# Attention and routing passes of a graph network: ScalarE's list reordered, TensorE's maxima ahead of its query products, key buffers cleared one by one

## The diff under test

In attention GpSimd no longer waits at the start for all clears: VectorE clears the first key buffer, raises `cleared`, then clears the other three, each with its own increment, and GpSimd waits for each buffer's clear before it first fills it. TensorE makes the transposes of the step ahead and then the maxima of the step behind ahead of the first half of the query products. ScalarE's register load moves from the end of its list to before its wait on `fell`. In routing ScalarE first does the edge parts and one-hot rows of the step ahead, then the register load, and only then waits for `fell`; the weights' exponential moves behind the copy to `to_node`.

```diff
 # attend, gpsimd
-                pool.wait_ge(cleared, 1)
                 def body(st):
                     n, r = st.n(), st.slot()
+                    if isinstance(st.i, int) and st.i == 0:
+                        pool.wait_ge(cleared, r + 1)
 # attend, vector
+                V.memset(kv[0][:], 0.0)
                 for r in range(R):
-                    V.memset(kv[r][:], 0.0)
                     V.memset(mn[r][:], 0.0)
                     V.memset(acc[r][:], 0.0)
...
                 dve.drain().then_inc(cleared, 1)
+                for r in range(1, R):
+                    V.memset(kv[r][:], 0.0)
+                    dve.drain().then_inc(cleared, 1)
 # attend, scalar
                         take_q(st, 1)
+                    if st.real(3) and st.place(3) == 0:
+                        act.load(regs, T.owner[0:1, ds(st.n(3) * 2, 2 * R)])
                     if st.real(-1):
                         n = st.n(-1)
                         act.wait_ge(fell, f.at(fell, n))
...
                         op.then_inc(rescaled, 1)
-                    if st.real(3) and st.place(3) == 0:
-                        act.load(regs, T.owner[0:1, ds(st.n(3) * 2, 2 * R)])
 # attend, tensor
                     if st.real(1):
-                        n = st.n(1)
+                        n, r = st.n(1), st.slot(1)
                         pe.wait_ge(hot, f.at(hot, n))
-                        bring_q(st, 0)
+                        pe.wait_ge(hot_copied, f.at(hot_copied, n, back=1))
+                        for t in range(S):
+                            op = T_.transpose(hot_ps[...], to_edge[r][...], identb[:])
+                        op.then_inc(hot_turned, 1)
                     if st.real(-1):
...
                             op = T_.matmul(m_ps[:, t, 0:3, :], to_edge[r][:, t * P:(t + 1) * P], parts[:, :, t // B, :], start=True, stop=True)
                         op.then_inc(brought, 1)
                     if st.real(1):
-                        (the hot_copied wait, the transposes and hot_turned)
+                        bring_q(st, 0)
 # route_flash, scalar: now first in body
+                    if st.real(1):
+                        n, r = st.n(1), st.slot(1)
+                        act.wait_ge(gathered[r], ...)
+                        act.wait_ge(turned, f.at(turned, n, back=2))
+                        A.copy(edge_parts[...], low_parts(r)).then_inc(parted, 1)
+                        act.wait_ge(rows_in[r], st.turn(1) * 16 + 16)
+                        A.activation(to_edge[r][:], to_edge[r][:], ACT.Abs, bias=minus_p[:])
+                        act.drain()
+                        A.activation(to_edge[r][:], to_edge[r][:], ACT.Relu, bias=k.ones[:, 0:1], scale=-1.0).then_inc(hot, 1)
+                    if st.real(1) and st.place(1) == 0:
+                        act.load(regs, T.owner[0:1, ds(st.n(1) * PAIRS, PAIRS * R)])
                     if st.real(-1):
                         act.wait_ge(fell, f.at(fell, n))    # then dropped, as before
...
 # behind it, before: edge_parts, to_edge (hot), aT (copied), wv (weighed), other (others), to_node (hot_copied)
 # behind it, after:  other (others), aT (copied), to_node (hot_copied), wv (weighed)
...
-                    if st.real(2) and st.place(2) == 0:
-                        act.load(regs, T.owner[0:1, ds(st.n(2) * PAIRS, PAIRS * R)])
-                steps(act, STEPS, R, 2, 3, body)
+                steps(act, STEPS, R, 1, 3, body)
```

More of the change, by code:

```diff
@@ L1206, in body @@
                     if st.real(1):
-                        n = st.n(1)
+                        n, r = st.n(1), st.slot(1)
                         pe.wait_ge(hot, f.at(hot, n))
-                        bring_q(st, 0)
+                        pe.wait_ge(hot_copied, f.at(hot_copied, n, back=1))
+                        for t in range(S):
+                            op = T_.transpose(hot_ps[:, t * P:(t + 1) * P], to_edge[r][:, t * P:(t + 1) * P], identb[:])
+                        op.then_inc(hot_turned, 1)
                     if st.real(-1):
@@ L1782, in body @@
                 def body(st):
+                    if st.real(1):
+                        n, r = st.n(1), st.slot(1)
+                        act.wait_ge(gathered[r], st.turn(1) * (16 * G) + 16 * G)
+                        act.wait_ge(turned, f.at(turned, n, back=2))
+                        A.copy(edge_parts[st.n_slot(2, 1)][:].rearrange("p (t x) -> p t x", t=G), low_parts(r)).then_inc(parted, 1)
+                        act.wait_ge(rows_in[r], st.turn(1) * 16 + 16)
[4 more added lines that the diff above has]
+                        act.load(regs, T.owner[0:1, ds(st.n(1) * PAIRS, PAIRS * R)])
                     if st.real(-1):
@@ L1794, in body @@
                         n, r = st.n(1), st.slot(1)
[L1795 to L1800, removed]
                         act.drain()
-                        A.activation(to_edge[r][:], to_edge[r][:], ACT.Relu, bias=k.ones[:, 0:1], scale=-1.0).then_inc(hot, 1)
+                        A.activation(other[st.n_slot(2, 1)][:], to_edge[r][:], ACT.Abs, bias=far[:], scale=NEG).then_inc(others, 1)
+                    if st.real(1):
+                        n = st.n(1)
                         act.wait_ge(turned, f.at(turned, n))
@@ L1805, in body @@
                         A.copy(aT[st.n_slot(2, 1)][:], aT_ps[0:G * K, 0:P]).then_inc(copied, 1)
+                    if st.real():
+                        n, r = st.n(), st.slot()
+                        act.wait_ge(hot_turned, f.at(hot_turned, n))
+                        act.wait_ge(summed, f.at(summed, n, back=R))
+                        A.copy(to_node[r][:].rearrange("p t n -> p (t n)"), hot_ps[:]).then_inc(hot_copied, 1)
                     if st.real(-1):
@@ L1810, in body @@
                         A.activation(wv[st.n_slot(2, -1)][:, :, :, EXPERTS], terms[st.n_slot(2, -1)][:], ACT.Exp).then_inc(weighed, 1)
[L1811 to L1820, removed]
                     if st.real(1):
```

## What the kernel has to compute

```python
for l in range(L):                                   # 3 layers, 8 heads of 32
    Q, K, V = (_typed_transform(xh, W[l], node_type) for W in (W_Q, W_K, W_V))
    scores = sum(Q[dst] * _typed_transform(K[src], W_E[l], edge_type), -1) / scale * mu[l].T[edge_type]
    m = segment_max(scores, dst)
    e = exp(scores - m[dst])
    w = e / (segment_sum(e, dst)[dst] + 1e-10)
    agg = segment_sum(V[src] * w[..., None], dst)    # then Wo, layer norms and an MLP
...
e = leaky_relu(a_src[src] + a_dst[dst], 0.2)         # routing, 4 heads of 4 experts
ee = exp(e - segment_max(e, dst)[dst])
agg = segment_sum(h[src] * ee[:, :, None], dst) / segment_sum(ee, dst)
# layer norm and top 2 of 4 experts; then the experts' MLPs
```

## The kernel as it stood

| what | value |
|---|---|
| time before, median of 3 | 11131.08 us (11115.55 to 11141.92) |
| profiled execution, its own time | 11125.57 us |
| its span | 11123.9 us |
| busy: PE, DVE, POOL, ACT | 74%, 65%, 56%, 40% |
| gathers in attention layers 2 and 3 together | 2048, 1000 ns each |
| gathers in attention layer 1 | 1024, 1000 ns each |
| gathers in routing | 1120, 947 ns each |
| granted TensorE clock, mean over the span | 0.886 of full speed |

### Its profile

One profiled execution on the slowest core, in us unless ns is written; L12 is line 12 of the kernel. 1 busy time (PEld: TensorE's weight loads), 2 busy tenths in 40 slices (PEclk: granted clock), 3 DMA queues, 4 the chain that ended last, 5 costly groups with the idle time before them and its releaser, 6 DMA issues. The chain is left out here.

```text
span 11123.9 us, 198804 instructions
## 1 busy us (share of the span) xinstructions
PE 8229.2 (74%) x53827; PEld 6671.1 (60%) x53827; DVE 7265.0 (65%) x15470; ACT 4434.5 (40%) x10425; POOL 6272.2 (56%) x6342
## 2 busy tenths in 40 slices
PE   0000559999988779999897799997952888877699
PEld 0000447777767567777685577776841666665587
DVE  6801568888855678888665788886655666655222
ACT  0000335555522456556323466564210555544122
POOL 0777756666645757777456577774532666654000
PEclk9999989999989989999899899998975777766899
DMA  1101356677621467777213577774112222277101
GB/s 36 23 2 34 124 161 199 198 203 201 176 59 42 151 186 213 212 213 213 78 48 112 175 211 212 215 212 124 48 57 71 38 37 38 38 31 26 40 27 47
DMA packets 948241, 1259.80 MB, mean 113 GB/s; under 512 B 400958, under 2 KB 695998, under 8 KB 947428
## 3 DMA queue, kind: packets, MB, share of 16 engines
q0 software_dynamic: 340992, 682.02, 26.5%
q1 hardware_dynamic: 469460, 516.42, 15.1%
q10 hardware_dynamic: 137616, 59.45, 2.0%
HBM read 1118.24 MB, written 306.23 MB: 128 GB/s over the span
## 5 line engine op out<-in xcount | busy, mean ns | idle before, releaser
L996 POOL DMA_INDIRECT attend_kv<-kv_table,attend_stage x2048 | 2048.1, 1000 | 929.7 <-issue 849.9
L1668 POOL DMA_INDIRECT flash_gb<-h_table,flash_stage x1120 | 1060.5, 947 | 638.3 <-issue 430.2
L996 POOL DMA_INDIRECT attend_first_kv<-kv_table,attend_first_stage x1024 | 1024.2, 1000 | 557.8 <-issue 521.0
L1185 PE MATMUL attend_sums_ps<-attend_kv,attend_to_node 128*128 128x264 f32 x4096 | 1118.6, 419 | 32.0 <-DVE attend_kv L1113 21.8
L161 POOL DMA_INDIRECT gnn_edges<-gnn_rec_kept,gnn_pos_kept x832 | 884.1, 1063 | 283.3 <-issue 269.7
L1694 DVE TENSOR_REDUCE flash_big<-flash_spread_ps 128x4 f32<-128x1024 f32 x560 | 673.4, 1223 | 373.9 <-PE flash_spread_ps L1862 371.4
L1185 PEld LDWEIGHTS attend_sums_ps<-attend_kv,attend_to_node 128*128 128x128 f32 x4096 | 775.2, 199 | 181.1 <-issue 48.3
L1175 PE MATMUL attend_q_ps<-attend_qs,attend_to_edge 128*128 128x256 bf16 x6144 | 820.8, 287 | 73.7 <-ACT attend_to_edge L1136 73.5
L1175 PEld LDWEIGHTS attend_q_ps<-attend_qs,attend_to_edge 128*128 128x128 bf16 x6144 | 617.2, 104 | 256.5 <-issue 101.7
L1023 DVE TENSOR_REDUCE attend_sg<-attend_kv 128x32 f32<-128x1024 f32 x512 | 624.6, 1220 | 55.4
L1019 DVE TENSOR_TENSOR attend_kv<-attend_q_ps,attend_kv 128x1024 f32<-128x1024 f32 x512 | 621.4, 1214 | 34.6 <-DMA attend_kv<-kv_table,attend_stage 34.6
(11 more groups left out here) (501 smaller groups left out, 19860.3 us busy)
## 6 DMA issues: line engine op xcount, KB each, us to landing
kv_table<-project_kp SPq DMA_DIRECT2D x100, 780.0 KB, 3.6
group_sums<-attend_acc SPq DMA_DIRECT2D x512, 132.0 KB
attend_to_edge<-gnn_rows SPq DMA_DIRECT2D x256, 256.0 KB
kv_table<-project_first_kp SPq DMA_DIRECT2D x50, 780.0 KB, 3.6
flash_to_edge<-gat_rows SPq DMA_DIRECT2D x140, 256.0 KB, 3.2
group_sums<-attend_first_acc SPq DMA_DIRECT2D x256, 132.0 KB, 3.1
attend_first_to_edge<-gnn_rows SPq DMA_DIRECT2D x128, 256.0 KB, 4.5
attend_kv<-kv_table,attend_stage POOLq DMA_INDIRECT x2048
```

The source lines that it names most:

```text
L996: pool.indirect_dma_start(out=kv[r][:, t, :], out_offset=None, in_=k.KT, in_offset=bass.IndirectOffsetOnAxis(ap=stage[r][:, t:t + 1], axis=0),
L1185: op = T_.matmul(sums_ps[:, a, 0:AW], to_node[r][:, t, :], kv[r][:, t, D:KV], start=(t % B == 0), stop=(t % B == B - 1))
L1668: pool.indirect_dma_start(out=gb[r][:, t * HROW:(t + 1) * HROW], out_offset=None, in_=k.HT, in_offset=bass.IndirectOffsetOnAxis(ap=stage[r ...
```

## Forecast, written ahead of the run

No engine was taken as full in routing: waits bounded its steps, then GpSimd at 10.6 us; in attention TensorE was 93% busy. Routing 150, attention 15 and clears 32 made about 197 us off 11131: 10935 us, range 10850 to 11060.

## Timing with the edit

Faster: a run takes 1.0% less time than it did.

The changed kernel takes 11010.68 us (median of 4 runs, 10995.44 to 11035.34), against 11128.17 us for the kernel before in the same comparison (11115.55 to 11141.92): a ratio of 0.9896, with a 95% interval of 0.9874 to 0.9919. That is 117 us less, where 197 us were forecast. The profiled execution's span went from 11123.9 to 11015.6 us. The granted TensorE clock was 0.890 of full speed, against 0.886.

The account below looks back on a forecast made before the run.

Parts of the forecast that it names:

- routing: Routing steps: nearly all of TensorE's 1.7 us wait for ScalarE's edge parts goes; 11.5 to 10.5 us, about 150 us over 140 steps.
- attention's steps: Attention: TensorE's wait of 9.0 us in 600 for VectorE's shift can go, partly lost to merged maxima; 15 us over three layers.
- the clears: Start of each attention layer: three of four 3.5 us key-buffer clears leave the path to the first gather; 32 us in all.
- the next limit: Routing: GpSimd's busy and issue time, 735 us for 69.4 steps, 10.6 us a step, limits the step next.
- The feared cost: Attention: TensorE stands 0.3 us at the maxima in each of 384 steps, 115 us; with nil routing gain 11215 us; slower 0.06.

## Afterwards

### Why the prediction was right in direction and too large

The kernel became faster by 117 us, not 197, within the range of 10850 to 11060 us. The sum had three terms: routing was put far too high, attention's steps far too low and the clears somewhat low. That the time still fell inside the range is in part luck, as 129 us too much in routing met 69 us too little in the two others.

The main cause of the measured gain is attention, by two parts of the change: with only the transposes and the maxima put ahead of the query products, the kernel took 64 us less (0.57%, interval 0.41 to 0.74%), and with only the clears of the key buffers split up 52 us less (0.47%, interval 0.30 to 0.63%). Their intervals overlap, so which of the two is larger isn't shown. With only ScalarE's routing list reordered it took 21 us less (0.19%, interval 0.09 to 0.30%), and with only the register load in attention moved nothing changed (ratio 0.9999).

**Routing, forecast 150 us, measured 21: the step that failed.** The prediction took TensorE's wait of 1.7 us a step for ScalarE's edge parts, said that nearly all of it should go, and let GpSimd at 10.6 us a step be the next limit. The wait did go: from 117.7 us to 1.6 us in 900 us of the first 100 steps. But what TensorE does next is bring the maxima back, for which VectorE must have merged them, and then the next spread product, for which VectorE must have emptied the buffer of the one before the last. TensorE now waits there instead: 96.0 us at the spread products against 6.5 before, and 42.9 us for the merged maxima, where before there was no such wait. Before (8700 to 9600 us):

```profile
PE flash_aT_ps L1874 <- ACT flash_edge_parts L1797: 117.7, 74, 3.7
...
PE flash_spread_ps L1859 <- DVE flash_big L1694: 6.5, 20, 0.4
```

And in the changed kernel (8615 to 9515 us), with the wait that was thought removed under two other names:

```profile
PE flash_spread_ps L1863 <- DVE flash_big L1696: 96.0, 83, 1.5
...
POOL flash_gb L1670 <- DVE flash_wv L1717: 80.5, 55, 2.6
PE flash_back_ps L1884 <- DVE flash_whole L1755: 42.9, 52, 1.5
...
PE flash_aT_ps L1878 <- ACT flash_edge_parts L1789: 1.6, 2, 0.8
```

The wait had lain mostly beside others that ended a little earlier. A step became 0.3 us shorter, 11.2 to 10.9 us. Nor was GpSimd the next limit: its busy and issue time were 9.8 us of such a step, and it waited 80.5 us for VectorE to free buffers. With the whole change but the edge parts moved back behind ScalarE's wait for VectorE (`fell`), the wait came back at 117.4 us; routing took 19 us more in the profile, but the kernel's gain over the one before was the same 1.05% in its times, against 1.04% with the whole change. So a wait of over 100 us in each 900 us was worth 19 us of routing by the profile and nothing by the times; which of the two holds isn't settled. More of a step hung on the loop between TensorE's spread products and VectorE's maxima: with the whole change and the fourth spread product put ahead of the 16 sum products, VectorE's wait for spread products fell from 154.4 to 6.6 us in 900, a step took 10.5 us, and routing 25 us less in the profile. The Trainium skill, Perfetto Trace Analysis, Optimization Strategies, advises, where the matmul engine idles for others, to work on those engines that block the critical path. The trace agrees, once the path is known: ScalarE was the engine named in the wait, and the loop with VectorE was on the path.

A second part of the same term also failed: 140 steps were counted alike, at 11.5 us. The 800 us of routing from which the forecast took that figure (9100 to 9900 us) mix two kinds. Here are late stretches of the kernel before, then of the changed one:

```profile
9800.00:10200.00 400.00, 298.49 (x2053) 239.16 (x2054) 217.69 (x560) 181.81 (x479) 212.13 (x224) 0.62 0.79 30
```

```profile
9715.00:10115.00 400.00, 287.01 (x2016) 227.21 (x2017) 217.43 (x559) 177.11 (x471) 209.87 (x223) 0.62 0.76 29
```

224 and 223 gathers in 400 us make 14.3 us a step in both, with the DMA engines busy 79% and 76% of the time for 30 GB/s, where in the first 100 steps 25% moved 38 GB/s. About 40 of the 140 steps are of this kind: the kernel before came to them at about 9740 us, after some 800 of its 1120 gathers. No reordering tried here sped them up. The queue of GpSimd's gathers in the kernel before (packets, MB, share of 16 DMA engines), from 8700 to 9600 us and then from 9800 to 10200 us:

```profile
q0 software_dynamic: 20568, 8.60, 13.0%
```

```profile
q0 software_dynamic: 7200, 3.01, 70.4%
```

So a packet of this queue held a DMA engine for 0.09 us early and for 0.63 us late, at the same mean size. Why was not tried; it stays open. One candidate lies in the kernel's source: routing has its own list of edges, and the places behind the last of them are filled with one and the same row number, so that the late gathers may all read one row.

**Attention's steps, forecast 15 us, measured 64 (55 by the profile): mis-sized.** The prediction let only TensorE's wait for VectorE's shift count, and by a stretch of layer 2 where it was 9.0 us in 600. That is 0.17 us a step and 64 us over 384 steps, of which the prediction kept 15 and gave the rest to the wait for merged maxima, without a row for it. Over the whole layers the wait was larger still: layer 1 alone had 55.9 us of it and layers 2 and 3 another 44.7. It also held that the earlier maxima would bring VectorE nothing, since the scan behind them needs a transpose that comes no earlier. It does come earlier: that transpose itself waited for the shift, and the shift for the maxima. With the maxima made first, the shift runs beside the query products. In layers 2 and 3, with only this order changed, VectorE's waits at the shift and at the scan went from 102.9 and 12.8 us to 15.7 and 67.7: 32 us less, against 37 us by which these layers became shorter. Whether the transposes' move or the maxima's matters more was not separated. The feared cost, TensorE standing at the merged maxima, was real (51.7 us in layer 1 of the changed kernel), and what went was more: 55.9 us of TensorE's wait for the shift there.

**The clears, forecast 32 us, measured 52 alone, with an interval of 33 to 70: right in kind, a little low.** Three clears of 3.5 us left the path to the first gather, and with each of them 0.82 us that VectorE stood idle in front of it, which the forecast left out: 13.0 us a layer and not 10.6, and 39 us over three layers. With only the clears split up, the first gather of layer 1 began 7.5 us after the layer's first clear, against 20.6 before. VectorE still does all four before its first multiply, so that one came only 8.5 us earlier, but the second came 11.2 us earlier, since it no longer waited for a gather. TensorE and ScalarE start 13 us earlier too, and what their lead adds was not separated.

### What to carry to other kernels

Before a wait is counted as gain, look at what the same engine would wait for next if that one were gone: a wait that ends last by a little hides another. Scale a row to all its steps before anything is taken off it. Estimate from a whole layer or phase, not from one stretch, and see whether the steps at its end take as long as those at its start. Where a short product stands behind long work in a list and starts a chain on another engine that this engine later waits for, put it first; a reordering is worth what the chain between the engines loses, and costs no work.

### What the runs showed of the hardware

VectorE's clears and GpSimd's gathers ran beside each other without loss: with only the clears split up, the gathers beside VectorE's three clears of 3.52 us in layer 1 took 1.00 us from the third on, and the clears 3.52 us as without gathers beside them. The Trainium skill, SBUF — State Buffer, Who interferes with whom, says that a VectorE instruction with at most one input from SBUF and outside the two-port modes doesn't contend with GpSimd; the trace agrees, with those 1.00 us against a median of 998 ns over the layer.

With a drain and an increment behind each clear VectorE stood idle for 1.02 us before the next; in the kernel before, without them, it stood for 0.82 us in front of the second to fourth clear of a key buffer.

Gathers of the same size cost the DMA engines very different shares: their queue kept 13.0% of the 16 engines' time busy early in routing and 70.4% late, at 0.09 and 0.63 us a packet. GpSimd's own time for one gather didn't show it: 608.43 us for 644 early and 212.13 for 224 late, 0.94 and 0.95 us each.
